# Attention with a gated output projection on eight cores: the projection cut into quarters of a tile and spread over the attention steps, and the repeat value read earlier

## The edit

- A tile's projection is cut into four products, each of one half k and of 128 of the 256 output columns (`piece`). A piece stands alone behind a `pv`. The two halves k aren't added in PSUM: each goes through the gate and is added to `x_r` by itself (`add_part`).
- The pieces are given steps by `FIRST_PIECE`, a first step and a number of steps for each tile of two pieces: batch 0, k = 0 from step 46, 4 steps a tile; batch 0, k = 1 from step 78, 3 steps a tile; batch 1, k = 0 from step 103 and batch 1, k = 1, tiles 4 to 7 from step 119, 2 steps a tile. That is 16 + 16 + 16 + 8 = 56 pieces.
- `finish` keeps four products of k = 1 for tiles 0 to 3 (`first_half`) and the part of the last heads for tiles 4 to 7. VectorE and GpSimd now gate and add four pairs, one more than before; three of them GpSimd adds (before two).
- `normalise` of k = 0 moves from the last group of a batch to the third, and the loads of x to the second group; `x_r` has room for both batches.
- The test for values out of range moves ahead of `o_last`, and `repeat` is set before the last pairs are gated. `stage_3` no longer waits for the stores; the wait stands in a last block on SP. VectorE and SP had two such branches each; they have one now.

```
-    LATE_TILES = {STEPS - 3: 0, STEPS - 2: 1}
-    POOL_ADDS = list(range(len(LATE_TILES), TILES - 2, 2))
+    LATE = TILES // HB
+    LAST = B * KD * TILES - LATE
+    POOL_ADDS = list(range(0, TILES - 2, 2))
...
+    FIRST_PIECE = {(b, 0): ((b * NG + 2) * STEPS + 14, 4) for b in range(B - 1)}
+    FIRST_PIECE |= {(b, 1): ((b + 1) * NG * STEPS + 14, 3) for b in range(B - 1)}
+    FIRST_PIECE |= {(B - 1, 0): ((G_ALL - 2) * STEPS + 7, 2), (B - 1, 1): ((G_ALL - 1) * STEPS + 7, 2)}
+    FIRST_CHUNKS = (5, 8, 10, 12)
+    pieces = {}
+    for (b, k), (first, pace) in FIRST_PIECE.items():
+        tiles = range(LATE, TILES) if (b, k) == (B - 1, KD - 1) else range(TILES)
+        for i, t in enumerate(tiles):
+            for half in range(2):
+                pieces.setdefault(first + (2 * i + half) * pace // 2, []).append((b, k, t, half))
...
+        def piece(b, k, t, half):
+            number = part_number(b, k, t)
+            rows = PLACED_ROWS if (b, k) == (B - 1, KD - 1) else slice(0, P)
...
+            if number and half == 0:
+
+                pe.wait_ge(y_free, number)
+            pe.wait_ge(o_ready, chunk_count(b, k, t))
+            columns = slice(half * P, (half + 1) * P)
+            mm = nc.tensor.matmul(projected[:, columns], o[rows, k, t * P:(t + 1) * P], wo_s[rows, k, columns],
+                                  start=True, stop=True)
+            if half:
+                mm.then_inc(y_full, 1)
...
+                for what in pieces.get(n, ()):
+                    piece(*what)
...
         def finish():
-            project_placed(LATE)
+            for t in range(2):
+                first_half(t)
...
             mm.then_inc(den_turned, 1)
-            project_placed(LATE + 1)
+            for t in range(2, LATE):
+                first_half(t)
...
-            for t in range(len(LATE_TILES), LATE):
-
-                project_tile(B - 1, t, sums[:, t % 2 * D:(t % 2 + 1) * D])
-            for t in range(LATE + 2, TILES):
-                project_placed(t)
...
+        def add_part(b, k, t):
+            number = part_number(b, k, t)
+            dve.wait_ge(y_full, number + 1)
...
+                dve.wait_ge(res_ready, number)
+            to, into = gated[:, t % 2], x_r[:, b, t // NT, t % NT]
+            nc.vector.tensor_tensor(to, projected, gate[:, b, t // NT, t % NT], ALU.mult).then_inc(y_free, 1)
+            dve.wait_ge(y_free, number + 1)
+            nc.vector.tensor_tensor(into, into, to, ALU.add).then_inc(res_ready, 1)
...
-def stage_3(eng, repeat, finished, B):
+def stage_3(eng, repeat, finished):
     eng.wait_ge(finished["repeat_ready"], 1)
-    eng.wait_ge(finished["out_stored"], out_stores(B))
     return eng.If(eng.value_load(repeat[0:1, 0:1], min_val=0, max_val=P) > 0)
...
+        @block.sync
+        def _(sp):
+            sp.wait_ge(finished["out_stored"], out_stores(B))
```

More of the change, by code:

```diff
@@ L1175, in split_thirds @@
     jobs = [(b, name) for b in range(B) for name in "qk"]
[L1177 to L1204, removed]
@@ L1292, in slot, with part_number, parts_before, last_pair @@
         return ((G * STEPS + s) * 2 + i) % RING
[L1294 to L1299, removed]
-    def spread(chunk):
[L1303 to L1309, removed]
+    def part_number(b, k, t):
+        if b == B - 1 and k == KD - 1:
+            return TILES * (KD * b + k) + (t - LATE if t >= LATE else t + LATE)
+        return TILES * (KD * b + k) + t
+    FIRST_PIECE = {(b, 0): ((b * NG + 2) * STEPS + 14, 4) for b in range(B - 1)}
[8 more added lines that the diff above has]
+                pieces.setdefault(first + (2 * i + half) * pace // 2, []).append((b, k, t, half))
+    def parts_before(n):
+        return sum(half for m, all_of in pieces.items() if m < n for b, k, t, half in all_of)
+    def last_pair(t):
+        if t == 0:
+            return scores[:, 0, 0:2, D:2 * D]
+        if t == 2:
+            return sums[:].rearrange("p (t d) -> p t d", t=2)
+        return scores[:, (t - LATE) // 2, 0:2, 0:D]
+    def last_tile(t):
+        return last_pair(t - t % 2)[:, t % 2]
+    def spread(chunk):
+        return scores[:, RING - 1, chunk, 0:CHUNK]
+    def chunk_count(b, k, t):
+        ends = b == B - 1 and k == KD - 1
+        if not ends:
+            return NCH * (KD * b + k) + t * P // CHUNK + 1
+        return NCH * (KD * b + k) + (t * P // CHUNK + HALF_CHUNKS) % NCH + 1
     def gated_pair(t):
@@ L1373, in group @@
                 sc.shift_rows(sp, wait, G + 1)
-            if g == 1 and b:
+            if g == 2 and b:
                 store(b - 1)
-                place_heads(G - 1)
         def program():
@@ L1394, in program @@
             store(B - 1)
-            wait(out_stored, out_stores(B))
-        when_wanted(sp, program)
+            if exact:
+                wait(out_stored, out_stores(B))
+        when_wanted(sp, program, thirds and thirds["move"])
     @block.tensor
@@ L1429, in pv @@
             last.then_inc(pv_done, 1)
-        def project_tile(b, t, region=projected):
-            if t == 0:
+        def piece(b, k, t, half):
+            number = part_number(b, k, t)
+            rows = PLACED_ROWS if (b, k) == (B - 1, KD - 1) else slice(0, P)
+            if number == 0 and half == 0:
                 pe.wait_ge(weights_loaded, 32)
-            pe.wait_ge(o_ready, chunk_count(b, t))
-            for i in range(KD):
-                mm = nc.tensor.matmul(region, o[:, i, t * P:(t + 1) * P], wo_s[:, i],
-                                      start=(i == 0), stop=(i == KD - 1))
-            mm.then_inc(y_full, 1)
+                if not exact:
+                    pe.wait_ge(sc.max_free, QT * B)
+            if number and half == 0:
[6 more added lines that the diff above has]
+                mm.then_inc(y_full, 1)
         def group(G):
@@ L1700, in program @@
             evacuate(G_ALL - 1, 1)
+            gate_pair(0)
             normalise_last()
-            if not exact:
-                find_out_of_range()
-            for t in range(len(LATE_TILES), TILES, 2):
-                gate_pair(t)
-            t = TILES - 2
-            dve.wait_ge(y_free, TILES * B)
-            nc.vector.tensor_tensor(residual_pair(t), residual_pair(t), gated_pair(t), ALU.add).then_inc(res_ready, 2)
             if not exact:
@@ L1713, in program @@
                                         ).then_inc(finished["repeat_ready"], 1)
-        when_wanted(dve, program)
+            for t in range(2, TILES, 2):
+                gate_pair(t)
+            t = TILES - 2
+            dve.wait_ge(y_free, LAST + TILES)
+            nc.vector.tensor_tensor(residual_pair(t), residual_pair(t), gated_pair(t), ALU.add).then_inc(res_ready, 2)
+        when_wanted(dve, program, thirds and thirds["split"])
     @block.gpsimd
```

145 lines of the change are left out of this document (74 added, 71 removed).

## The computation

```
xn = layernorm(x)
q, k, v = projections of xn through rank-128 factors, rotary parts added to q and k
attn = softmax(q k^T / sqrt(272))            # per head, 1024 x 1024
s = concat_heads(attn v) @ Wo + bo
g = silu(ternary_ffn(xn))
out = x + s * g
```

## The kernel as it stood

| | us |
|---|---|
| median of 3 runs (lowest, highest) | 438.22 (438.17, 438.33) |
| profiled execution, its time | 439.0 |
| its span, slowest core | 437.1 |
| spans of the eight cores | 432.0 to 437.1 |
| TensorE busy, all matmuls | 380.5 |
| ScalarE busy | 339.9 |
| VectorE busy | 185.0 |
| GpSimd busy | 117.0 |

### Its profile

The page is one execution under the profiler, slowest core; times in us unless marked ns, Lnnn a source line. Parts: engine busy times, 40 slices in busy tenths (PEclk is TensorE's granted clock), DMA queues, the critical chain, the costliest instruction groups (busy, mean ns, idle before and its releaser), DMA issues.

```text
span 437.1 us, 6375 instructions; the slowest of 8 cores (432.0 to 437.1 us)
## 1 busy us (share of the span) xinstructions
PE 380.5 (87%) x2398; PEld 139.7 (32%) x2398; DVE 185.0 (42%) x285; ACT 339.9 (78%) x433; POOL 117.0 (27%) x108
## 2 busy tenths in 40 slices
PE   5796899999989987999888888888899998888790
PEld 5343356657546551111111111111122311111260
DVE  2586885896495741121000018005322210086732
ACT  1547667777645567999999999999988799999700
POOL 6046873974943730000000000440000000007111
PEclk9598899999999988999999999999999999999997
DMA  7935403255803201002003205324201033042002
GB/s 198 254 97 122 120 3 121 75 127 123 228 6 123 72 6 49 1 0 41 13 1 68 55 1 112 106 34 102 62 0 49 24 65 58 1 91 73 14 23 73
DMA packets 24436, 30.49 MB, mean 70 GB/s; under 512 B 5104, under 2 KB 17200, under 8 KB 24400
## 3 DMA queue, kind: packets, MB, share of 16 engines
q1 hardware_dynamic: 24400, 30.04, 26.9%
HBM read 15.50 MB, written 10.55 MB: 60 GB/s over the span
## 4 chain that ended last, share of the span: by engine, by line
ACT 27%; PE 23%; DVE 5%; issue 5%; DVEq 0%
ACT probs L1557 27%; PE sums L1427 13%; PE scores L1461 4%; PE shared L1436 2%; DVE raw L1580 2%; DVE den_s L1602 2%; PE shared L168 1%; PE sums L1467 1%; PE scores L1498 1%; PE scores L1497 1%; DVE o L1605 0%; PE scores L1530 0%; PE sums L1436 0%; DVE den_max L1598 0%; PE scores L1515 0%
## 5 line engine op out<-in xcount | busy, mean ns | idle before, releaser
L1557 ACT ACTIVATE probs<-scores 128x1024 f32<-128x1024 f32 x256 | 236.5, 1153 | 12.1 <-PE scores L1461 11.8
L1427 PE MATMUL sums<-probs,v_ones 128*32 128x512 f32 x1024 | 136.4, 604 | 25.3 <-ACT probs L1557 19.3
L1461 PE MATMUL scores<-stack_q,stack_k 49*128 49x512 f16 x512 | 77.9, 382 | 3.0 <-PEq L229 3.0
L1733 POOL TENSOR_TENSOR gated_bias<-gate_s,bo_s 128x1024 f32<-128x1024 f32 x4 | 9.5, 2382 | 222.7 <-DMA x_r<-in_x 222.3
L1580 DVE COPY raw<-sums 128x512 f32<-128x512 f32 x16 | 11.1, 692 | 124.9 <-PE sums L1427 124.9
L1461 PEld LDWEIGHTS scores<-stack_q,stack_k 49*128 49x128 f16 x512 | 14.7, 94 | 106.1 <-ACT probs L1557 94.2
L1427 PEld LDWEIGHTS sums<-probs,v_ones 128*32 128x32 f32 x1024 | 20.6, 107 | 86.9 <-ACT probs L1557 81.6
L757 ACT ACTIVATE bank<-bank 128x512 f32<-128x512 f32 x32 | 18.8, 587 | 36.3 <-PE bank L506 36.2
L506 PE MATMUL bank<-xT,pack 128*128 128x512 f32 x64 | 34.5, 674 | 5.0 <-DVE v_ones L939 2.1
L570 PE MATMUL bank<-wdn_t,h_parts 128*128 128x256 f16 x256 | 32.7, 273 | 1.6 <-DVE h_parts L893 1.6
L506 PE MATMUL bank<-yT,wup_t 128*128 128x512 f16 x128 | 33.5, 385 | 0.0
(11 more groups left out here) (135 smaller groups left out, 410.2 us busy)
## 6 DMA issues: line engine op xcount, KB each, us to landing
stack_q<-q_halves SPq DMA_DIRECT2D x48, 64.0 KB, 2.2
stack_k<-k_halves SPq DMA_DIRECT2D x48, 64.0 KB, 2.2
q_full<-rot_q SPq DMA_DIRECT2D x4, 512.0 KB, 4.3
k_full<-rot_k SPq DMA_DIRECT2D x4, 512.0 KB, 4.7
x_r<-in_x SPq DMA_DIRECT2D x4, 512.0 KB, 4.8
out<-x_r SPq DMA_DIRECT2D x8, 256.0 KB, 2.2
den_s<-raw SPq DMA_DIRECT2D x28, 64.0 KB, 2.3
o<-raw SPq DMA_DIRECT2D x28, 64.0 KB, 2.3
```

Of the source, the lines that this page charges most:

```text
L1427: last = nc.tensor.matmul(sums[32 * j:32 * j + 32], v_ones[:, b, s % KT, g * GH + j], probs[:, s % 2, j], start=(s % KT == 0), stop=(s % K ...
L1461: mm = nc.tensor.matmul(scores[:, slot(G, s, i), r], sc.stack["k"][rows, g, col, s % KT * P:(s % KT + 1) * P], sc.stack["q"][rows, g, col, ...
L1557: nc.scalar.activation(probs[:, n % 2, 2 * i:2 * i + 2], scores[:, (2 * n + i) % RING], ACT.Exp, scale=SCORE_SCALE).then_inc(exp_done, 1)
L1733: nc.gpsimd.tensor_tensor(gated_bias[:], gate[:, b, k], bo_s[:].unsqueeze(1).broadcast_to([P, NT, D]), ALU.mult).then_inc(gated_bias_ready, 1)
```

## Forecast, written ahead of the run

ScalarE was taken to bound attention steps without projection, TensorE those with it. Steps gain 2.0 and the stretch behind them 7.5, together 9.5, so 438.2 becomes 428.7 us; range 423.8 to 433.0.

## Timing with the edit

The edit saved 1.5% of the run time.

The changed kernel took 432.01 us, median of four executions, against 438.2 before. Ratios, and the times given from here on, are of executions in which no die was slowed against the other, which leaves out one of 478.27 here. The ratio of the other three is 0.9846, 95% interval 0.9806 to 0.9887. By the ratio that is 431.5 us, 1.5% faster. Predicted were 428.7, a gain of 9.5 where 6.7 were measured; the interval reaches from 5.0 to 8.5, so the gain is real and the forecast one is too large.

The account below looks back on a forecast made before the run.

Parts of the forecast that it names:

- What bounds the steps: Attention steps: ScalarE bounds those without projection, TensorE those with it; loss 9.9 us before, 7.9 with the change, 2.0 gained.
- The chain of two steps: TensorE scores, two exponentials, `pv`, then the piece: 3.42 + x against 3.67 us plain, room 0.25.
- TensorE's own sum: Scores 0.53 and `pv` 1.00 make 1.53 + x us a step, room 0.30; binds batch 1.
- The price of a piece: TensorE in the steps: x = 0.42 us, entry and exit 0.19 plus two passes of 128 columns, 0.23.
- Behind the steps: From the last `pv` to the last store's issue: last heads' products start at 4.3, before 8.78; 4.0 us saved.
- the added pair of gatings lies in VectorE's idle time: Behind the steps: the extra gating on VectorE was to cost nothing within the 4.0 us saved.
- The end: Last store, read, branch and fetch: with the stretch behind the steps 13.1 us instead of 20.6, 7.5 saved including the 4.0.
- the last store has landed by then: At SP's end, 12.8 us: landing at most 3.3 behind the store's issue, at 12.1, so it holds nothing up.
- the cheap piece: Rival in the steps: entry and exit hide, x = 0.25 to 0.33; at 0.29 the time is 421.4 us; chance 0.14.
- the dear ones: Rivals in the steps: weight load not hidden, x = 0.52, 434.3 us, chance 0.12; or x = 0.63, 440.5 us, chance 0.05.
- the late `projected`: Rival in groups 6 and 7: VectorE hands `projected` back late, up to 0.5 in 12 tiles, 434.7 us; chance 0.05.
- the uncovered fetch: Rival at the end: stores still hold SP's branch or the last wait costs a fetch; 431.3 us; chance 0.1.

Follow-up runs that it names:

- both columns in a visit: Changed kernel with both column halves of a tile in one TensorE visit, 28 visits instead of 56, behind `pv`: 456.59 us, ratio 0.9933 to before.
- 32 columns: Changed kernel with pieces multiplying only 32 of their 128 columns, the rest left out: loss in the steps 4.0 us against 7.7; no total time given.
- the quarters: Changed kernel with each piece between the scores and `pv` instead of behind `pv`: 450.07 us, ratio 0.9772 to before.
- the 256 columns: Kernel of the quarters ahead of `pv`, but one product of 256 columns a tile and k: 449.01 us, before 461.27.
- the other chip: The changed kernel again, unaltered, on another chip: 453.43 us against 460.98 before, ratio 0.9831.
- SP reading still earlier: Kernel of 256 columns ahead of `pv`, GpSimd's first addition after the spread copy, SP reading `repeat` ahead of the last four stores: 447.11 us, ratio 0.9696 to before.

## Review

### Why the prediction was right, and where it was off

- **What bounds the steps** was right with the pieces behind `pv`. The chain of two steps and TensorE's own sum give 7.9 for the changed kernel (measured 7.7), 11.2 for both columns in a visit (11.0) and 3.4 for 32 columns (4.0). The 9.9 of the kernel before were read off the timeline and are no test of it (9.7 by phases). Ahead of `pv` the same account fell short: 2.9 for the quarters (3.7) and about 1 for the 256 columns (3.5).
- **The price of a piece** was right: 0.42 forecast, 0.42 in the rows. Its parts are less sure: entry and exit of 0.19 and two passes that follow their columns would give 0.25 at 32 columns, and 0.34 are measured. It was the right price because it was put together from rows of the same width.
- **By batch**: 2.7 forecast, 2.95 measured for k = 0; 2.3 and 2.4 for k = 1; 2.8 and 2.4 for batch 1. Of batch 1's pieces the first sixteen lose 2.0, where 1.9 were forecast, and the last eight 0.4, where it was 1.0. These have 64 rows of contraction, and some of the next scores start beside them, which the sum didn't have:

```profile
412.54 0.37 PE L1472 MATMUL shared<-wo_s,o 64*128 64x128 f32 x1
...
412.55 0.39 PE L1498 MATMUL scores<-stack_q,stack_k 49*128 49x512 f16 x1
```

- **Behind the steps** 4.0 were forecast and 15.75 - 12.29 = 3.5 measured. The step that failed is "the added pair of gatings lies in VectorE's idle time": the gating does, but GpSimd's addition that follows it ran against the spread copy. Without it the gain is 4.4.
- **The end**: 3.5 forecast, 7.88 - 4.73 = 3.15 measured on the median core; the read and the fetch on SP each took about 0.2 longer than I had. The step "the last store has landed by then" held narrowly, and its bound was wrong: landing came 3.8 to 4.8 behind the issue, where I had "at most 3.3", and SP's last wait ended at 4.25 to 4.84. On the slowest core the two are 0.02 apart, so the end there may have waited for the landing.
- **The sum**: by medians over the cores the phases give 2.0 + 3.5 + 3.1 = 8.6 of the forecast 9.5; the time gives 6.7, on the other chip, by the ratio, 7.8. About 0.6 of the difference lies outside the span: time less longest core was 1.8 to 1.9 before and 2.2 to 2.5 with the change. Why is open. In the two profiled executions the span fell by 6.3, and there nothing is left over. From step 46 to 127 the slowest core gained 2.1 and behind them 6.1 (0.5 under the median, with the store's issue of 1.04); it lost 0.9 as its first exponential came at 168.7 and not 167.8, and 1.0 as its first sixteen steps took 33.55 and not 32.58. Cores of one kernel differ by as much in both (162.6 to 167.8, and 32.6 to 33.7, before), so these 1.9 are chance: which core came last.
- **Rivals**: the cheap piece and the dear ones are excluded by the 0.42 in the rows, the late `projected` by the 0.0 us of idle time ahead of L1472 in the profile's groups. That of the uncovered fetch was wrong as a whole, with 3.15 gained; but the landing came later than I had allowed, and with SP reading still earlier it did hold the end on most cores.
- Two slips of the working change no forecast. By its own sum the kernel gets slower than before from x = (9.9 + 7.5 + 15.6) / 56 = 0.589 on, not 0.595; and the range's upper end of 433.0 stops short of the dear piece's 434.3, which it was said to reach.
- The Trainium skill's rule that a weight load only overlaps matmuls of another row group ("TensorE: Matmul & The Clock Gate", The mechanism) would have made it 0.52 by the prediction's estimate; the trace disagrees in this case with 0.42.

What I didn't see in the rows of before is that the place of a piece in the step mattered as much as three quarters of its columns (4.0 and 3.7): the 0.28 that `pv` waits stood in the earlier trace rows.

### What to carry to other kernels

Filler work belongs in front of the instruction that waits, not behind it: the same 56 pieces cost 7.7 us behind `pv` and 3.7 ahead of it. The gain came where a wait was there to be filled, in batch 0; in batch 1, with a piece in each step, there was none, and the move brought out a wait for VectorE instead. When the bound alternates between two engines, write each cycle with its number of steps and its room, the long ones too, and choose the size of the filler for the tightest: small where a chain binds, large where the engine's own sum or the hand-over from another engine does. A missing gap in a timeline is no proof of no loss; compare counts with the pitch.

### What the runs showed of the hardware that I had not expected

- A float32 product of 128x128 on 32 columns costs 0.34 us between other work, on 128 columns 0.42, on 256 columns 0.63.
- Beside a float32 product with 64 rows of contraction the next scores, another product of another type, started 0.01 us behind it.
- VectorE's SBUF copy of 128x512 took 1.37 instead of 0.43 beside a GpSimd addition of 1.26; GpSimd's was not slowed. The final addition with two SBUF inputs, partly beside GpSimd's in both kernels, took 1.31, before 1.02.
- Behind the taken branches the profile shows packets of instructions of 8 and 16 KB on the cores' 16 DMA engines, which also move the stores. In the last 8.8 us of the changed kernel's slowest core there are two of 16 KB, 2.7 us of packet time together; over all cores one took 0.9 to 1.7. The 256 KB store that ran beside them landed after 3.8 to 4.8 us instead of 2.4.

```profile
q14 instruction: 7, 0.06, 2.8%
q8 instruction: 2, 0.03, 1.9%
```
